# Eight-core two-layer gated block: packed loads, one-step LayerNorm, another top-2 gate, one-operation expert mix, bias through TensorE

## The diff under test

- The 24 loads become 18, each of one contiguous stretch of one packed array per core. The first holds the context and the key weights that TensorE needs first. The context for stage c comes already laid out in blocks of 32 with its ones (1 MB in place of 0.5 MB), so GpSimd's `c_vp` falls away.
- TensorE's filler ahead of the first product goes from 2 products of 128x512 to 12 of 128x128.
- LayerNorm: VectorE's shift and ScalarE's normalising become one operation, (x - mean) * rstd, on VectorE for stages a and b and on GpSimd for c and d.
- Stage b's gate: the two largest logits are replaced by match_replace and found by comparing, in place of max_index, a cast and two comparisons with an iota.
- Stage d's mix: one VectorE operation, w1 + e*w2; the factor 1/(1+e) moves to where q, k and v leave PSUM. ScalarE's part of the mix falls away.
- `e_yb` falls away; TensorE adds the value bias through two more products per batch (`e_b`), and the last projection reads the attention's result directly.
- Buffers: `xn` doubled, `a_v` and `c_km` one per batch; the exponentials reuse the experts' space.

```diff
+LOADS = {
+    "ctx0": [("ctxt0", KT * P), ("wk0", KT * D)],
+    "x0": [("x0", D), ("ident", P), ("eps", 2)],
+    "v": [("wv0", KT * D)],
...
+    "q": [("wq0", KT * D), ("turn_q", 2 * P)],
+    "x1": [("x1", D), ("ctxt1", KT * P), ("decay", P)],
+    "k1": [("wk1", KT * D)],
+    "x2": [("x2", D), ("ctxt2", KT * P)],
+    "we0": [("we0", KT * 2 * D)],
...
+    "vp": [("vp0", H * BLK), ("vp1", H * BLK), ("vp2", H * BLK), ("vp3", H * BLK)],
...
+                if s[2:] == "nm":
+
+                    k = s[0]
+                    pool.wait_ge(sem[f"{k}_rstd_done"], t + 1)
+                    after(pool, f"{k}_tr.full", t + 1 - TWO)
+                    nc.gpsimd.tensor_scalar(xn[k][now][:, :], stream[t], mv[k][now][:, 0:1], rstd[k][now][:, 1:2],
+                                            ALU.subtract, ALU.mult).then_inc(sem[f"{k}_xn_done"], 1)
...
-                    nc.scalar.activation(xn[:, :], stream[t][:, :], ACT.Identity, bias=nmr[k][now][:, 0:1],
-                                         scale=rstd[k][now][:, 1:2]).then_inc(sem[f"{k}_xn_done"], 1)
...
-                    nc.scalar.activation(d_wx[:, j], c["wx"][:, bass.ds(chosen[t][0] * (3 * KT * D) + j * KT * D, KT * D)], ACT.Copy,
-                                         scale=top["d"]["r"][now][:, 0:1]).then_inc(sem[f"d_c{j}"], 1)
...
+                    nc.scalar.activation(vp["e"][now][:, :, 0:HD], by_heads(psum(s, t)[:, 0:D]), ACT.Copy,
+                                         scale=d_r[now][:, 0:1]).then_inc(sem["d_v.free"], 1)
...
-                    nc.vector.tensor_copy(it["if"][:, :], it["ix"][:, 0:2]).then_inc(sem[f"{s}_if_done"], 1)
...
+                    nc.vector.match_replace(b_left[now][:, 0:LG - 2], b_lg[now][:, E0:LG], b_lg[now][:, 0:LG - 2], TAKEN).then_inc(sem["b_left_done"], 1)
...
+                    nc.vector.scalar_tensor_tensor(d_wx[:, j], expert(chosen[t][1], j), d_e[now][:, 0:1], expert(chosen[t][0], j), ALU.mult,
+                                                   ALU.add).then_inc(sem[f"{s}_done"], 1)
...
+                    for k in range(IDLE):
+                        mm(psum(s, t)[:, 0:P], nothing[:, :], nothing[:, :])
...
+                if s == "e_b":
+
+                    pe.wait_ge(sem["d_bx"], 2 * (t + 1))
+                    for k in range(KT):
+                        mm(psum("e_o", t)[:, 0:D], d_bx[t][:, 3 * KT + k:3 * KT + k + 1].broadcast_to([P, P]), wo[:, k], k, KT)
```

More of the change, by code:

```diff
@@ L43 @@
     "rows": [("be", D), ("bc1", D), ("bo", D)],
-    "k1": [("wk1", KT * D)],
-    "q1": [("wq1", KT * D), ("wc1", KT * D)],
-    "mix": [("wh", KT * P), ("wx", E1 * 3 * KT * D), ("wo", KT * D)],
-}
[L48 to L54, removed]
+    "q1": [("wq1", KT * D)],
@@ L57 @@
+    "vp": [("vp0", H * BLK), ("vp1", H * BLK), ("vp2", H * BLK), ("vp3", H * BLK)],
+    "c1": [("wc1", KT * D), ("wh", KT * P), ("wo", KT * D)],
+    "mix": [("wx", E1 * 3 * KT * D)],
+}
+PLACES = [part for parts in LOADS.values() for part in parts]
+LOAD_OF = {name: load for load, parts in LOADS.items() for name, _ in parts}
 SCHEDULE = {
     "pe": """
-        warm.0 a_k.0 a_tr.0 a_q.0 a_v.0 a_k.1 a_r.0 a_v.1 a_tr.1 a_o.0 a_q.1 c_k.0 c_k.1 a_k.2 c_k.2 b_tr.0 a_r.1 a_v.2 a_tr.2
-        a_o.1 b_g.0 a_q.2 b_m0.0 a_k.3 a_v.3 b_w.0 b_tr.1 b_m1.0 b_g.1 a_tr.3 b_be.0 a_r.2 a_q.3 b_m2.0 a_o.2 b_m3.0 b_m1.1
@@ L67 @@
+        e_mt.3 e_v.2 e_u.3 e_b.1 e_o.1 e_v.3 e_b.2 e_o.2 e_b.3 e_o.3
     """,
     "act": """
[L69 to L72, removed]
@@ L125, in steps, with products @@
     return [(name, int(batch)) for name, batch in (entry.rsplit(".", 1) for entry in SCHEDULE[engine].split())]
-def products(step):
+TAKEN_BY = {step: engine for engine in SCHEDULE for step in steps(engine)}
+def products(step, t):
+    if step == "e_b":
+        return ["e_o"]
+    if step == "e_o" and ("e_b", t) in TAKEN_BY:
+        return []
     return [f"{step}{g}" for g in range(NG)] if step in FOUR else [step]
@@ L139, in user_before @@
 def user_before(step, t):
-    order = [(u, at) for name, at in steps("pe") for u in products(name) if bank_of(u, at) == bank_of(step, t)]
+    order = [(u, at) for name, at in steps("pe") for u in products(name, at) if bank_of(u, at) == bank_of(step, t)]
     at = order.index((step, t))
@@ L224, in build @@
         mxt = {s: sb(f"{s}_mxt", P, dt=F32R) for s in "ce"}
[L225 removed]
+        pt = {s: [c[f"we{j}"][:, i * GH * P:(i + 1) * GH * P].rearrange("p (j q) -> p j q", q=P) for j in pair for i in range(2)]
+              for s, pair in (("c", (0, 1)), ("e", (2, 3)))}
         turned_y = {s: sb(f"{s}_ty", GH, NB, BLK) for s in "ce"}
@@ L260, in after, with landed, chosen_by, expert @@
                 eng.wait_ge(sem[event], count)
+        def landed(eng, *names):
+            for load in dict.fromkeys(LOAD_OF[name] for name in names):
+                eng.wait_ge(sem[f"loaded_{load}"], 16)
+        def chosen_by(engine, t, n):
+            _, values = nc.values_load_multi_w_load_instructions(
+                d_ix[t % TWO][0:1, 0:n], engines=[engine], min_val=0, max_val=E1 - 1,
+                skip_runtime_bounds_check_because="the padding of the logits is below any of them")
+            return values
+        def expert(index, j):
+            return c["wx"][:, bass.ds(index * (3 * KT * D) + j * KT * D, KT * D)]
         def run(eng, engine, step_fn):
@@ new lines, in step @@
+                if s in ("c_z2", "e_z2"):
+                    k = s[0]
+                    pool.wait_ge(sem[f"{k}_rz_done"], t + 1)
+                    after(pool, f"{k}_y_done", t)
+                    for m in range(KT):
+                        heads = slice(2 * m, 2 * m + 2)
+                        ins = nc.gpsimd.tensor_tensor(zy[k][:, m].rearrange("p q o r -> p o q r"), turned_y[k][:, heads, :, 0:HD],
+                                                      rz[k][:, heads].unsqueeze(3).broadcast_to([P, 2, NB, HD]), ALU.mult)
+                    ins.then_inc(sem[f"{k}_zy_done"], 1)
@@ new lines, in step @@
+                if s == "d_i":
+                    pool.wait_ge(sem["d_ix_done"], t + 1)
+                    chosen[t] = chosen_by(mybir.EngineType.Pool, t, 1)
+                if s in ("d_c0", "d_c1", "d_c2"):
+                    j = int(s[3])
+                    if t == 0:
+                        landed(pool, "wx")
+                    after(pool, "d_parted", d_parts(s, t))
+                    after(pool, f"d_{'qkv'[j]}.full", t)
+                    plus(d_wx[:, j], d_part[:, :], expert(chosen[t], j)).then_inc(sem[f"{s}_done"], 1)
@@ L368, in _, with d_parts @@
             run(pool, "pool", step)
+        def d_parts(s, t):
+            shares = [step for step in steps("act") if step[0][:3] == "d_p"]
+            return shares.index((f"d_p{s[3]}", t)) + 1
         @block.scalar
@@ L375, in copy @@
                 return nc.scalar.activation(dst, src, ACT.Copy)
-            def weigh(s, t):
-                it, now = top[s], t % TWO
-                after(act, f"{s}_two_done", t + 1)
-                after(act, f"{s}_shares", 3 * (t + 1 - TWO))
-                nc.scalar.activation(it["e"][now][:, :], it["mx"][now][:, 1:2], ACT.Exp, bias=it["n"][now][:, 0:1]).then_inc(sem[f"{s}_e_done"], 1)
             def exps(s, t, g):
-                after(act, f"{s}_u.full", t + 1)
+                act.wait_ge(sem[f"{s}_u.full"], t + 1)
+                if t == 0:
+                    act.wait_ge(sem[f"we_lo{g // 2 if s == 'c' else 2 + g // 2}_done"], 1)
                 after(act, f"{s}_v.full", t)
@@ L441, in step @@
                 if s == "b_tr":
-                    after(act, "b_tr.full", t + 1)
+                    act.wait_ge(sem["b_tr.full"], t + 1)
                     after(act, "b_g.full", t + 1 - TWO)
@@ L446, in step @@
                 if s == "b_hi":
-                    after(act, "b_tr.free", t + 1)
+                    act.wait_ge(sem["b_tr.free"], t + 1)
                     after(act, "b_m3.full", t + 1 - TWO)
                     copy(b_th[now][:, :, :], b_t[now][:, :, :]).then_inc(sem["b_hi_done"], 1)
-                if s in ("b_e", "d_e"):
-                    weigh(s[0], t)
+                if s == "b_e":
+                    if t == 0:
+                        act.wait_ge(sem["filled"], 1)
+                    act.wait_ge(sem["b_two_done"], t + 1)
+                    after(act, "b_shares", 2 * (t + 1 - TWO))
+                    nc.scalar.activation(b_e[now][:, :], b_lg[now][:, :], ACT.Exp, bias=b_n[now][:, 0:1]).then_inc(sem["b_e_done"], 1)
+                if s == "d_e":
+                    act.wait_ge(sem["d_two_done"], t + 1)
+                    after(act, "d_shares", 3 * (t + 1 - TWO))
+                    for j in range(3):
+                        after(act, f"d_c{j}_done", t + 1 - TWO)
+                    nc.scalar.activation(d_e[now][:, :], d_mx[now][:, 1:2], ACT.Exp, bias=d_n[now][:, 0:1]).then_inc(sem["d_e_done"], 1)
                 if s == "b_w":
-                    after(act, "b_w.full", t + 1)
```

(116 more changed lines are left out.)

657 lines of the change are left out of this document (311 added, 346 removed), and 12 rows, old and new, of the table BANK.

## The computation

```python
# a
q, k, v = xpos(LN(x) @ Wq0), xpos_inverse(ctx @ Wk0), ctx @ Wv0
x = x + tanh(g) * ((q @ k.T * decay_mask) @ v)
# b
gate = softmax(LN(x) @ Wg + bg); keep the top 2, divide by their sum
x = x + tanh(g) * sum_e gate_e * (LN(x) @ We[e].T + be[e])
# c
y = softmax((LN(x) @ Wq.T + bq) @ (ctx @ Wk.T + bk).T / 4) @ ctx      # 16 heads of 16
x = x + tanh(g) * (y @ Wc.T + bc)
# d: h = LN(x); gate from the mean of h over tokens: relu(mean @ Wg1 + bg1) @ Wg2 + bg2, top 2
Wq, Wk, Wv, bq, bk, bv = the two chosen experts' parameters, weighted and summed
# e
x = x + tanh(g) * (attention(h @ Wq + bq, h @ Wk + bk, h @ Wv + bv) @ Wo + bo)
```

## Baseline

| what | value |
|---|---|
| time, median of 3 runs | 137.84 us (137.72 to 138.04) |
| span of the profiled execution, slowest core (core 7) | 136.0 us |
| spans of the eight cores in it | 130.7 to 136.0 us |
| TensorE busy | 119.2 us (88%) |
| VectorE busy | 98.3 us (72%) |
| ScalarE busy | 71.2 us (52%) |
| GpSimd busy | 44.3 us (33%) |
| loads and stores | 10.37 MB |

### Profiler output for the unedited kernel

One profiled execution on the slowest core, in us unless ns is written; L12 is line 12 of the kernel. 1 busy time (PEld: TensorE's weight loads), 2 busy tenths in 40 slices (PEclk: granted clock), 3 DMA queues, 4 the chain that ended last, 5 costly groups with the idle time before them and its releaser, 6 DMA issues.

```text
span 136.0 us, 3623 instructions; the slowest of 8 cores (130.7 to 136.0 us)
## 1 busy us (share of the span) xinstructions
PE 119.2 (88%) x1240; PEld 96.6 (71%) x1240; DVE 98.3 (72%) x321; ACT 71.2 (52%) x182; POOL 44.3 (33%) x85
## 2 busy tenths in 40 slices
PE   5579999999799999999999797999995899999632
PEld 2068899879567877878797575889784888787420
DVE  1123473876997999999657994846998989899351
ACT  3020669753003354303968346575966989954720
POOL 5623699899556442002036241002020000002200
PEclk9999999999999999999999996558999999999996
DMA  4899999998100000000000000000000000001111
GB/s 82 179 262 292 296 352 283 392 322 311 67 0 0 0 7 0 2 0 5 0 5 0 0 5 0 5 2 0 0 7 0 0 5 2 0 5 43 39 39 39
DMA packets 4433, 10.37 MB, mean 76 GB/s; under 512 B 576, under 2 KB 3008, under 8 KB 4288
## 3 DMA queue, kind: packets, MB, share of 16 engines
q1 hardware_dynamic: 4416, 10.15, 24.8%
HBM read 9.62 MB, written 0.52 MB: 75 GB/s over the span
## 4 chain that ended last, share of the span: by engine, by line
PE 51%; DVE 21%; issue 13%; ACT 6%; DMA 4%; POOL 1%; DVEq 1%; SPq 1%; ACTq 0%; POOLq 0%
PE bank L790 32%; PE bank L831 6%; PE bank L843 5%; DMA w_sb<-weights 4%; DVE stream L677 4%; DVE e_smx L684 3%; PE bank L822 3%; DVE c_smx L684 3%; DVE d_wx L783 1%; PE bank L795 1%; PE bank L834 1%; ACT c_km L402 1%; PE bank L961 1%; ACT we_h L375 1%; DVE stream L530 1%
## 5 line engine op out<-in xcount | busy, mean ns | idle before, releaser
L677 DVE SCALAR_TENSOR_TENSOR stream<-bank,b_wt,stream 128x256 f32<-128x256 f32 x32 | 15.3, 479 | 1.7 <-PE bank L790 1.1
L388 ACT ACTIVATE c_pt<-bank 128x512 f32<-128x512 f32 x16 | 8.4, 604 | 8.4 <-PE bank L834 8.4
L790 PEld LDWEIGHTS bank<-ctxt,w_sb 128*128 128x128 f32 x64 | 8.9, 214 | 4.0 <-DMA w_sb<-weights 3.7
L790 PE MATMUL bank<-we_h,b_th 128*128 128x512 f32 x32 | 11.5, 441 | 0.0
L300 POOL TENSOR_TENSOR e_xb<-stream,gbo 128x256 f32<-128x256 f32 x4 | 2.9, 728 | 25.2 <-DVE e_out L530 25.2
L790 PE MATMUL bank<-ctxt,w_sb 128*128 128x128 f32 x64 | 9.2, 299 | 2.1 <-DMA w_sb<-weights 2.1
L684 DVE TENSOR_REDUCE c_smx<-bank 128x4 f32<-128x512 f32 x16 | 10.2, 682 | 1.0 <-PE bank L822 0.8
L684 DVE TENSOR_REDUCE e_smx<-bank 128x4 f32<-128x512 f32 x16 | 10.3, 679 | 0.0
L790 PE MATMUL bank<-we_l,b_th 128*128 128x512 f32 x32 | 10.1, 395 | 0.0
L790 PE MATMUL bank<-we_h,b_tl 128*128 128x512 f32 x32 | 10.1, 395 | 0.0
L790 PE MATMUL bank<-d_t,d_wx 128*128 128x128 f32 x64 | 9.3, 298 | 0.5 <-DVE d_wx L783 0.4
(11 more groups left out here) (165 smaller groups left out, 306.1 us busy)
## 6 DMA issues: line engine op xcount, KB each, us to landing
w_sb<-weights SPq DMA_DIRECT2D x1, 3456.0 KB, 21.8
experts_sb<-experts SPq DMA_DIRECT2D x4, 512.0 KB, 8.3
w_sb<-weights SPq DMA_DIRECT2D x4, 256.0 KB, 5.8
stream<-x SPq DMA_DIRECT2D x4, 128.0 KB, 6.9
ctxt<-ctxt SPq DMA_DIRECT2D x4, 128.0 KB, 6.4
w_sb<-weights SPq DMA_DIRECT2D x1, 512.0 KB, 10.2
ctx_sb<-ctx SPq DMA_DIRECT2D x1, 512.0 KB, 11.8
out<-e_out SPq DMA_DIRECT2D x4, 128.0 KB, 1.7
```

The costliest lines, as they stand in the source:

```text
L388: nc.scalar.activation(pt[s][g][:, :, :], tiles(psum(f"{s}_u{g}", t)), ACT.Exp).then_inc(sem[f"{s}_u.free"], 1)
L677: nc.vector.scalar_tensor_tensor(stream[t][:, :], psum(s[:4], t)[:, i * D:(i + 1) * D], b_wt[now][:, e:e + 1], stream[t][:, :], ALU.mult, ...
L790: return nc.tensor.matmul(dst, lhs, rhs, start=k == 0, stop=k == last)
```

## Timing with the edit

New time over old: 1.028, so slower.

The changed kernel takes 141.7 us (median of three runs, 141.61 to 141.95 us) against 137.89 us before: a ratio of 1.028, 95% interval 1.026 to 1.030. It is slower, where faster by 3.8 us was forecast.

What follows compares the result with a forecast made beforehand. TensorE was taken to bound most of the span (88% busy), with the start, VectorE in stages b and d, and a serial tail elsewhere. 1.5 + 0.5 + 1.2 + 0.8 - 0.2 = 3.8 us gained: 134.0 us, range 130.6 to 137.4.

Steps and rivals of the forecast that it cites:

- The start: TensorE's first real product, at 7.33 us behind a key-weight load issued fourth, would begin near 5.8 us: 1.5 us gained.
- The slower pace of the products ahead of 16.5 us: Records of 0.22 to 0.26 us against 0.13 us later; an earlier full pace might give more, but nothing was counted.
- Stage b: The cast (0.72 us four times) and the shift go, normalising of eight tiles comes onto VectorE: 0.5 us gained.
- slow normalising on GpSimd: Rival: GpSimd's normalising exceeds ScalarE's 0.6 us and lengthens the path into stages c and d; part of the 138.8 us case.
- the cast that was counted as saved: In stage b, a cast that cost 0.72 us four times would go; part of the 0.5 us gain.
- Stages d and e: ScalarE loses 8.2 us of mixing, its normalising and the bias; one wait less before each mix: 1.2 us gained.
- The tail: At the end, ScalarE's 0.40 us step, its 0.30 us queue and part of the following 0.14 us go: 0.8 us gained.
- bias products: Some 3.2 us of extra TensorE work (8 of about 0.40 us), mostly placed where it waits: 0.2 us charged.
- The strongest way to the other side: Slow GpSimd normalising, VectorE's added work in stage b, bias products and an earlier clock fall: 138.8 us; chance of slower 0.10.
- a clock that falls earlier: Rival: TensorE's clock falls earlier and, with the bias products, eats the rest of the gain; part of the 138.8 us case.

Runs made afterwards that it cites:

- the last two kernels: Changed kernel with select's columns early, LayerNorms on ScalarE and gate copy split: 137.9 us; the same with value bias on ScalarE too: 136.9 us.

## Looking back

### Why the prediction was wrong

**The main cause of the slowdown** is the wait of one GpSimd step whose result nobody needed yet. The change packed the four columns that `select` reads into the fourth load. `select` fills a table for stage c and is first in GpSimd's list, so the first LayerNorm's variance, also a GpSimd step, waited behind it: it began at 10.24 us instead of 6.19 us, and the first normalised and transposed tile was copied out at 12.37 us instead of 8.50 us (9.34 us by the median before). With these four columns alone moved back to an early load, the kernel took 138.9 us instead of 141.7 us (1.013 of the time before instead of 1.028).

The first row maximum of stage c is used as a mark for the end of stages a and b. With the four columns moved back it came 3.6 us earlier, by the medians of the eight cores; with the same four columns late in the kernel before, and nothing else changed, it came 3.8 us later. The runs divide the whole delay of the mark up so:

| part | us at the mark, medians of eight cores | one core of each run (core 1 or 5) |
|---|---|---|
| `select` waiting for the fourth load | 3.6 | 4.31 |
| GpSimd's normalising in stage c | 0.6 | 1.50 |
| VectorE's normalising in stages a and b | 0.3 | 0.02 |
| the form of the gate's copy | 1.1 | 0.70 |
| left, not taken apart | -0.3 | 0.52 |
| whole | 5.3 | 7.05 |

The two columns show how far such a division can be trusted: the marks of one execution lie 1.1 to 3.4 us apart (48.48 to 51.90 us before), and core 1, the single core of before, is the earliest of its eight. The first row stands out clearly; the others are of the size of the spread. For GpSimd's normalising a stretch within each core is a better measure, and gives 1.1 us.

The mark is 5.3 us late, and in the profiled executions a further 0.7 us is lost behind it on cores at full clock, while the time grew by 3.8 us only. The slowest core before had a granted clock of 0.63 from 80 to 90 us and took 19.08 us from the first `d_h` (the hidden layer of stage d's gate) to the first row maximum of stage e, where a core at full clock took 14.83 us; the slowest of the cores read after took 15.85 us. In that stretch the difference in clock, whose cause no run shows, hid 3.1 us of the loss.

**The start, forecast as 1.5 us gained.** This step failed. It took the load of the key weights for what the start waits for. The key product did begin early, at 5.27 us (5.8 us forecast), but its result has to meet the query path (x load, variance, LayerNorm, transpose), and that was bound by GpSimd. The chain of waits of the slowest core before showed the key weights, because it follows only what ended last there; the step that was missed was to look which load each step of the other engines' lists would wait for after the packing. The late `select` itself accounts for 2.9 of the 3.6 us (it began at 8.00 us after the change and at 5.09 us with the columns back, medians). The rest appears to go with TensorE's clock, which was not varied by itself: on the core read after the change TensorE was busy 1.33 us from 5 to 10 us, and its granted clock was then 0.59 from 10 to 15 us; with the columns back it was busy 3.01 us and kept 1.00. With the columns back, `select` to the mark took 46.2 to 46.7 us on the cores at 1.00 from 10 to 20 us and 47.0 to 47.4 us on those at 0.83; after the change, with 0.66 to 0.83, it took 47.3 to 47.9 us. The same packing puts 384 KB ahead of x, so bn_stats began at 5.38 us instead of 2.79 us even without `select`; but with the columns back the first transposed tile was no later than before (medians 9.30 and 9.34 us), so this part was harmless. The slower pace of the products ahead of 16.5 us (0.22 to 0.26 us a record), for which the forecast counted nothing, was not the clock: it was granted at 1.00 from 5 to 20 us on that core.

**Stage b, forecast as 0.5 us gained.** Failed in two ways. The forecast's own rival, slow normalising on GpSimd, had a part: GpSimd takes 1.22 us for a tile that cost ScalarE 0.61 us, and these 1.22 us stand ahead of another LayerNorm's power in GpSimd's list. With stages c and d normalised on ScalarE again, the stretch from stage c's first variance to the mark was 1.1 us shorter on every core. VectorE's normalising, the other suspect, cost 0.3 us by the medians, less than the cores differ. And the cast that was counted as saved (0.72 us on average) had been slow for a reason that its successor shares: both wait for a GpSimd operation to end. Before, it was one cast of four that waited long, that of batch 1: 2.14 to 2.24 us on five of the eight cores, 0.38 to 0.70 us on the other three, where it began just ahead of the end of a subtraction. The copy that replaced it was held for 1.78 us on all eight cores, and for 1.84 to 2.17 us once all LayerNorms were normalised on ScalarE again; on the core read it ended within 0.02 us of GpSimd's subtraction (33.53 against 33.51 us). When the copy was split into columns of one, these passed in 0.14 us, and the comparison that followed ended within 0.02 us of the subtraction instead (33.06 against 33.04 us). The Trainium skill, page "SBUF — State Buffer", section "Who interferes with whom", says that VectorE and GpSimd share a pair of SBUF ports as an exclusive lock, that a copy, a cast or a tensor_scalar may take it, and that a VectorE operation with two inputs in SBUF contends with a GpSimd one that reads SBUF. The traces agree in these ends.

**Stages d and e, forecast as 1.2 us gained by ScalarE's lighter mixing.** Not there. ScalarE was relieved (55 us busy for 71 us), but it was not the bound: on cores at full clock the stretch from the first `d_h` to the first row maximum of e takes 14.83 us before and 14.70 us with the new mix. In the two stretches below (us, then busy time of TensorE, its weight loads, VectorE, ScalarE and GpSimd, granted clock, DMA share, GB/s; first the kernel before with its four columns late, then the changed one with the columns early and all LayerNorms on ScalarE) ScalarE loses 3.2 us, and TensorE and VectorE hardly change:

```profile
84.16:98.99 14.83, 13.57 (x189) 11.71 (x190) 12.91 (x52) 13.01 (x36) 2.05 (x5) 1.00 0.01 2
```

```profile
80.33:95.03 14.70, 13.33 (x188) 11.54 (x189) 13.04 (x54) 9.80 (x29) 1.42 (x5) 1.00 0.01 3
```

The kernel before and the changed kernel themselves give the same 14.83 us (core 4) and 14.70 us (core 5). The fastest core before would have shown a false gain of 1.5 us there (16.18 us), as its clock was down to 0.83 from 80 to 90 us.

**The tail, forecast as 0.8 us gained for 0.2 us of bias products.** The first number held (2.46 us from the last `e_yt`, the transposing of the attention's result, to the last result before, 1.67 us after). The second was mis-sized: the products add 1.7 us to the last stage, which is 0.9 us net (14.76 less 13.89 us) and the 0.8 us that the tail gave. With ScalarE adding the bias again, the stretch from the start of the last row maximum to that of the last result was 13.89 us instead of 14.76 us, with the granted clock at 1.00 in both. The forecast took the products to be placed where TensorE waits; but in TensorE's fixed list the products of a batch stand ahead of that batch's last projection, and VectorE takes its result ahead of the next batch's attention, so they moved both.

**The strongest way to the other side** was given a chance of 0.10 and 138.8 us. It named GpSimd's slow normalising and the bias products, both of which proved real, and a clock that falls earlier, which went with the wait at the start; it did not name that wait, which was larger than any of them.

With the columns, the normalising, the copy's form and the bias products all put back, the kernel took 0.998 of the time before (0.990 to 1.005). So even without its harmful parts the change gained nothing that the time shows, where 3.8 us were forecast.

### What to carry to other kernels

When loads are packed together, go through each engine's fixed list and ask for every step which load it now waits for: a step that is needed late but stands early turns a late load into a delay of everything behind it. A short operation moved to an idle engine delays everything behind it in that engine's list by its length (1.1 us here), so its place has to be chosen too. And a mean duration far over an operation's size (0.72 us for two columns) is a wait in disguise; replacing the operation by another that waits for the same thing saves little. And steps of about 1 us are compared over a stretch between two steps of the same core, not between one core of each run.

### What the runs showed of the hardware

- GpSimd took 1.22 us for (x - mean) * rstd over 128x256 with two scalars for each partition, 0.86 us for a multiplication by a constant written in blocks (`c_vp`), 0.73 us for the sum of two tiles of that size; VectorE took 0.41 us and ScalarE 0.61 us for the first.
- A VectorE copy of two columns was held for 2.15 us and a comparison of eight columns for 1.44 us beside a GpSimd subtraction, each up to its end, while one-column tensor_scalar operations beside it took 0.14 us. A cast of two columns in the kernel before was held for over 2 us on five cores and for 0.38 to 0.70 us on three, in one execution; it too ended with a subtraction.
- The granted clock falls in stretches that differ from core to core in one execution (0.66 to 0.97 from 80 to 85 us among cores 0 to 3 before), so that the slowest core's time hides or adds a microsecond or more. Stretches of the last stage repeated to 0.1 us on all cores (13.88 to 13.89 us without the bias products, 14.76 to 14.85 us with them, in the last two kernels), while the times of those kernels left a difference of 0.9 us open.
